# Attention by four heads at a time: 32-column value products and separate products with ones, in place of 64-column products by pairs of heads

### What does this kernel compute?

```python
# first attention
scores = jnp.einsum('bhqd,bhkd->bhqk', Q_, K_) / D_HEAD ** 0.5
scores = jnp.where(causal, scores, -1e9)
att = jnp.einsum('bhqk,bhkd->bhqd', jax.nn.softmax(scores, axis=-1), V_)
# ... residual, layer norm, feed-forward (512 -> 2048 -> 512), then the second attention
attn = jnp.einsum('bhnc,bhmc->bhnm', q, k) * SCALE
attn = jnp.where(attn_mask[:, None], -jnp.inf, attn)
x = jnp.einsum('bhnm,bhmd->bhnd', jax.nn.softmax(attn, axis=-1), v)
return x.reshape(B, N, C) @ proj_w + proj_b + query
```

### What does the change do?

The attention stage now takes four heads at a time, and works through 16 such quads, each in two halves of 512 queries. For each key block there are four value products of 32 columns, one for each 32-partition quarter of `acc`, and then four products of the same `probs` with a tile of ones, into the four quarters of `total`. ScalarE copies both out at the end of each half. The row maxima are taken in pieces of at most 512 columns, from three `s_bank` buffers of 512 columns (before: two of 1024), and joined by one more VectorE operation; `t_bank` has three buffers (before: two). The products of the maxima stand singly between the `t_bank` products. All loops over the steps are written out, and the units of maxima that the loops computed beyond the last step are gone. The look through the mask in the first attention moves from GpSimd to VectorE. The values lie in memory in rows of 512 bytes (before: 256).

```diff
-RING = 4
-SBANKS, TBANKS = 2, 2
-PROBS = 8
+RING = 3
+SBANKS, TBANKS = 3, 3
+PROBS = 4
...
-        vs = m.sb("vs", [P, 2, KB, 2, 2 * DH])
-        probs = m.sb("probs", [P, PROBS, CH])
+        vs = m.sb("vs", [P, 2, KB, HQ * DH])
+        probs = m.sb("probs", [P, PROBS, HQ, CH])
+        ones = m.sb("ones", [P, DH])
...
-        s_bank = m.ps("s_bank", [P, SBANKS, S])
+        s_bank = m.ps("s_bank", [P, SBANKS, CH])
         t_bank = m.ps("t_bank", [P, TBANKS, CH])
-        acc = m.ps("acc", [P, NCH, CH])
+        acc = m.ps("acc", [P, CH])
+        total = m.ps("total", [P, CH])
...
+            for g in range(N):
+                w = steps[g % NP][3]
+                if g >= PROBS:
+                    act.wait_ge(summed, g - PROBS + 1)
+                for h in range(HQ):
+                    u = HQ * g + h
+                    act.wait_ge(t_ready, u + 1)
+                    nc.scalar.activation(probs[:, g % PROBS, h, 0:w], t_bank[:, u % TBANKS, 0:w], ACT.Exp, scale=SCALE
+                                         ).then_inc(exps, 1)
+                if g and ends_half(g - 1):
+                    copy_acc(half_of(g - 1))
+                    copy_total(half_of(g - 1))
...
-                for h in range(2):
-                    last = nc.tensor.matmul(acc[2 * DH * h:2 * DH * (h + 1), hf, at:at + w], vs[:, r % 2, j, h, :],
-                                            probs[:, (2 * p + h) % PROBS, 0:w], start=j == 0, stop=True,
-                                            skip_group_check=True)
+                for h in range(HQ):
+                    last = nc.tensor.matmul(acc[DH * h:DH * (h + 1), at:at + w], vs[:, n % 2, j, h * DH:(h + 1) * DH],
+                                            probs[:, g % PROBS, h, 0:w], start=j == 0, stop=True, skip_group_check=True)
                 last.then_inc(used, 1)
...
+            def totals(g):
+                n, (hf, j, q0, w) = g // NP, steps[g % NP]
+                if starts_half(g) and g:
+                    pe.wait_ge(total_out, half_of(g))
+                at = q0 - hf * CH
+                for h in range(HQ):
+                    last = nc.tensor.matmul(total[DH * h:DH * (h + 1), at:at + w], ones[:, :], probs[:, g % PROBS, h, 0:w],
+                                            start=j == 0, stop=True, skip_group_check=True)
+                last.then_inc(summed, 1)
...
+            def program(masked):
+                for i in range(first):
+                    by_query(i, masked)
                 pe.wait_ge(row_ready, 1)
-                by_key(0, 0, 0, masked)
-                with pe.Fori(0, TURNS) as i:
-                    for r in range(SPB):
-                        todo, asked = maxima_schedule(r), 0
-                        for p in range(NP):
-                            while asked * NP < (p + 1) * (NS + 1) and asked < NS + 1:
-                                x, s = todo[asked]
-                                by_query(i, x, s, masked)
-                                asked += 1
-                            by_key(i, r + (p + 1) // NP, (p + 1) % NP, masked)
-                            values(i, r, p)
+                for h in range(HQ):
+                    by_key(0, h, masked)
+                for g in range(N):
+                    todo = list(asked[g])
+                    for h in range(HQ):
+                        if g + 1 < N:
+                            by_key(g + 1, h, masked)
+                        for i in todo[h * len(todo) // HQ:(h + 1) * len(todo) // HQ]:
+                            by_query(i, masked)
+                    values(g)
+                    totals(g)
```

More of the change, by code:

```diff
@@ L25 @@
 NCH = S // CH
-PAIRS = H // 2
-NSTEP = B * PAIRS
+HQ = 4
+QUADS = H // HQ
+NQ = B * QUADS
 KB = S // P
@@ L453, in _, with units_of, pieces @@
                             last.then_inc(rows_turned, 1)
-RING = 4
-SBANKS, TBANKS = 2, 2
-PROBS = 8
+RING = 3
+SBANKS, TBANKS = 3, 3
+PROBS = 4
 def attend(nc, tag, q, k, v, att, sums, mask=None, scan=None):
     causal = mask is None
-    SPB = RING if causal else 2 * PAIRS
-    TURNS = NSTEP // SPB
     ROWS = 3 * DH
[L479 to L494, removed]
+    HALVES = NCH * NQ
+    HT = CH // P
+    SCANS = 8
+    SCAN = B * KB // SCANS
+    steps = [(hf, j, q0, (hf + 1) * CH - q0) for hf in range(NCH) for j in range(KB)
+             for q0 in [max(hf * CH, j * P) if causal else hf * CH] if q0 < (hf + 1) * CH]
+    NP = len(steps)
+    N = NQ * NP
+    assert NP % 2 == 0
+    last_of_half = [max(p for p, x in enumerate(steps) if x[0] == hf) for hf in range(NCH)]
+    first_of_half = [min(p for p, x in enumerate(steps) if x[0] == hf) for hf in range(NCH)]
+    LOADS = (NCH + 1) * ROWS // DH * 16
+    def units_of(half):
+        hf = half % NCH
+        out = []
+        for t in ([3, 0, 2, 1] if causal else range(HT)):
+            for h in range(HQ):
+                w = (hf * HT + t + 1) * P if causal else S
+                out += [(half, h, t, c, c * CH, min(CH, w - c * CH)) for c in range((w + CH - 1) // CH)]
+        return out
+    def pieces(half):
+        return 1 if causal and half % NCH == 0 else 2
+    order = []
+    for half in range(HALVES):
+        units = units_of(half)
+        if half:
+            order += [units[0], (half - 1, "turn")] + units[1:]
+        else:
+            order += units
+    order.append((HALVES - 1, "turn"))
+    weight = [x[5] if x[1] != "turn" else 0 for x in order]
+    turn_at = [order.index((half, "turn")) for half in range(HALVES)]
+    unit_done = [max(i for i, x in enumerate(order) if x[0] == half and x[1] != "turn") + 1 for half in range(HALVES)]
+    first = turn_at[0] + 1
+    LEAD = sum(x[5] for x in units_of(1)) + 4 * CH
+    asked, at, cols, RAMP = [], first, 0, 3 * CH
+    done = sum(weight[:first])
+    for g in range(N):
+        n, p = divmod(g, NP)
+        cols += HQ * steps[p][3]
+        mine = []
+        goal = min(cols + LEAD, done + HQ * steps[p][3] + RAMP)
+        ahead = min(g + 3, N - 1)
+        must = turn_at[ahead // NP * NCH + steps[ahead % NP][0]]
+        while at < len(order) and (done < goal or at <= must):
+            mine.append(at)
+            done += weight[at]
+            at += 1
+        asked.append(mine)
+    assert at == len(order)
@@ L505, in attend @@
+        vs = m.sb("vs", [P, 2, KB, HQ * DH])
+        probs = m.sb("probs", [P, PROBS, HQ, CH])
+        att_sb = m.sb("att_sb", [P, 2, CH])
+        sum_sb = m.sb("sum_sb", [P, 2, CH])
+        ones = m.sb("ones", [P, DH])
+        unit_max = m.sb("unit_max", [P, 2, HQ * HT])
+        row_max = m.sb("row_max", [P, 2, HQ * HT])
+        neg_max = m.sb("neg_max", [HQ * HT, P], F32R)
         ident = m.sb("ident", [P, P])
@@ L543, in attend @@
         used = m.sem("used")
-        att_out = m.sems("att_out", NCH)
+        summed = m.sem("summed")
+        acc_out = m.sem("acc_out")
+        total_out = m.sem("total_out")
         att_stored = m.sems("att_stored", 2)
+        sum_stored = m.sems("sum_stored", 2)
         block = m.block()
[L548 to L557, removed]
@@ L559, in attend, with half_of, ends_half, starts_half @@
-        FIRST = [(0, s) for s in range(NS)] + [(1, 0), (0, "turn")] + [(1, s) for s in range(1, KB)]
+        def half_of(g):
+            return g // NP * NCH + steps[g % NP][0]
+        def ends_half(g):
+            return g % NP in last_of_half
+        def starts_half(g):
+            return g % NP in first_of_half
         @block.sync
         def _(sp):
[L563 to L575, removed]
-                for h in range(2):
[L577 to L583, removed]
@@ new lines, in load_qk @@
+            def load_qk(n):
+                rows = slice(n * HQ * DH, (n + 1) * HQ * DH)
+                for j, part in enumerate((0, 1, 0)):
+                    for hf in range(NCH):
+                        sp.dma_start(qs[j * DH:(j + 1) * DH, n % RING, hf, :, :].bitcast(FP32),
+                                     q[part][rows, hf * CH:(hf + 1) * CH].rearrange("(h d) n -> d h n", h=HQ)
+                                     ).then_inc(qk_loaded[n % RING], 16)
+                for j, part in enumerate((0, 0, 1)):
+                    sp.dma_start(ks[j * DH:(j + 1) * DH, n % RING, :, :].bitcast(FP32),
+                                 k[part][rows, :].rearrange("(h d) n -> d h n", h=HQ)).then_inc(qk_loaded[n % RING], 16)
@@ L584, in put_maxima, with load_v @@
+            def load_v(n):
+                sp.dma_start(vs[:, n % 2, :, :], v[n:n + 1, :, :].rearrange("a (j p) d -> p (a j) d", p=P)
+                             ).then_inc(v_loaded[n % 2], 16)
+            def put_maxima(half):
+                n, hf = divmod(half, NCH)
+                sp.wait_ge(s_free, turn_at[half] + 1)
+                sp.dma_start(qs[ROWS:ROWS + 1, n % RING, hf, :, :].bitcast(FP32).rearrange("a h (t n) -> a (h t) n", n=P),
                              neg_max[:, :].bitcast(FP32)).then_inc(neg_loaded, 16)
@@ new lines, in store_att, with store_sums @@
```

(228 more changed lines are left out.)

107 lines of the change are left out of this document (24 added, 83 removed).

### Where does the old version spend its time?

One profiled execution on the slowest core, in us unless ns is written; L12 is line 12 of the kernel. 1 busy time (PEld: TensorE's weight loads), 2 busy tenths in 40 slices (PEclk: granted clock), 3 DMA queues, 4 the chain that ended last, 5 costly groups with the idle time before them and its releaser, 6 DMA issues. The chain is left out here.

```text
span 3691.9 us, 48670 instructions
## 1 busy us (share of the span) xinstructions
PE 3323.3 (90%) x14548; PEld 1999.8 (54%) x14548; DVE 1934.7 (52%) x2241; ACT 1343.7 (36%) x2360; POOL 717.0 (19%) x350
## 2 busy tenths in 40 slices
PE   5999979999999927999999967299999999999957
PEld 4888854444444416878887856144444434444436
DVE  6556545545555555444444438465555555555543
ACT  1222214444444412222222222135555555555521
POOL 3313346100000011122222235330020020020025
PEclk8999979999999968999999988679999999999979
DMA  6566564444444332111111125622232232232259
GB/s 206 178 208 208 178 154 111 88 88 92 92 92 87 84 112 74 46 47 46 47 46 46 46 85 180 181 56 59 57 81 63 54 82 58 58 81 61 55 162 290
DMA packets 360733, 372.82 MB, mean 101 GB/s; under 512 B 225121, under 2 KB 264578, under 8 KB 360578
## 3 DMA queue, kind: packets, MB, share of 16 engines
q1 hardware_dynamic: 339522, 297.92, 31.8%
q0 software_dynamic: 21056, 72.92, 6.5%
HBM read 251.72 MB, written 118.49 MB: 100 GB/s over the span
## 5 line engine op out<-in xcount | busy, mean ns | idle before, releaser
L712 DVE TENSOR_REDUCE att_row_max<-att_s_bank 128x1 f32<-128x1024 f32 (+7 forms) x1072 | 1048.8, 990 | 859.1 <-PE att_s_bank L758 474.4
L692 ACT ACTIVATE att_probs<-att_t_bank 128x512 f32<-128x512 f32 (+3 forms) x1792 | 891.4, 549 | 974.9 <-PE att_t_bank L774 612.5
L793 PE MATMUL att_acc<-att_probs,att_vs 128*64 128x512 f32 (+3 forms) x3584 | 888.5, 574 | 0.0
L758 PE MATMUL att_s_bank<-att_ks,att_qs 96*128 96x512 f32 x1876 | 669.1, 442 | 83.9 <-issue 58.4
L758 PEld LDWEIGHTS att_s_bank<-att_ks,att_qs 96*128 96x128 f32 x1876 | 305.4, 196 | 699.8 <-issue 590.1
L774 PE MATMUL att_t_bank<-att_qs,att_ks 97*128 97x512 f32 (+3 forms) x1796 | 592.7, 405 | 0.0
L774 PEld LDWEIGHTS att_t_bank<-att_qs,att_ks 97*128 97x128 f32 x1796 | 337.4, 196 | 47.7 <-ACT att_probs L692 0.8
L793 PEld LDWEIGHTS att_acc<-att_probs,att_vs 128*64 128x64 f32 x3584 | 177.7, 135 | 252.1 <-issue 235.1
L1122 DVE CAST ffn_g_hi<-ffn_gelu 128x512 fp32r<-128x512 f32 x128 | 85.1, 665 | 356.0 <-ACT ffn_gelu L1035 355.6
L661 POOL TENSOR_SCALAR att_addend<-att_bits 128x8192 bf16<-128x8192 uint8 x5 | 104.5, 20903 | 821.0 <-DMA att_bits<-in_mask 821.0
L1035 ACT ACTIVATE ffn_gelu<-ffn_hid,ffn_b 128x512 f32<-128x512 f32 x128 | 88.0, 688 | 420.4 <-PE ffn_hid L1155 420.3
(11 more groups left out here) (141 smaller groups left out, 3906.0 us busy)
## 6 DMA issues: line engine op xcount, KB each, us to landing
att_qs<-scratch_q0h SPq DMA_DIRECT2D x70, 256.0 KB, 4.5
att_ks<-scratch_k0h SPq DMA_DIRECT2D x70, 256.0 KB, 6.0
att_qs<-scratch_q1h SPq DMA_DIRECT2D x70, 256.0 KB, 4.3
att_ks<-scratch_k1h SPq DMA_DIRECT2D x70, 256.0 KB, 6.0
att_vs<-scratch_v SPq DMA_DIRECT2D x132, 128.0 KB, 6.8
scratch_v<-proj_full SPq DMA_DIRECT2D x64, 256.0 KB
scratch_att<-att_att_sb SPq DMA_DIRECT2D x128, 128.0 KB
q_raw<-scratch_x POOLq DMA_DIRECT2D x10, 1024.0 KB, 9.8
```

The costliest lines, as they stand in the source:

```text
L692: nc.scalar.activation(probs[:, u % PROBS, 0:w], t_bank[:, u % TBANKS, 0:w], ACT.Exp, scale=SCALE).then_inc(exps, 1)
L712: nc.vector.tensor_reduce(row_max[:, r % 2, h * KB + t:h * KB + t + 1], s_bank[:, s % SBANKS, 0:w], AX.X, ALU.max).then_inc(s_free[s % SBA ...
L758: last = nc.tensor.matmul(to[:, k0:k1], qs[0:ROWS, r % RING, h, t * P:(t + 1) * P], ks[0:ROWS, r % RING, h, k0:k1], start=True, stop=True)
L793: last = nc.tensor.matmul(acc[2 * DH * h:2 * DH * (h + 1), hf, at:at + w], vs[:, r % 2, j, h, :], probs[:, (2 * p + h) % PROBS, 0:w], star ...
```

### How fast was the old version?

| what | value |
|---|---|
| time, median of 3 (lowest to highest) | 3693.23 us (3691.42 to 3696.34) |
| profiled execution, its span | 3691.9 us |
| busy: TensorE, VectorE, ScalarE, GpSimd | 3323.3, 1934.7, 1343.7, 717.0 us |
| maxima products (line 758) | 1876 matmuls, 669.1 us busy |
| value products (line 793) | 3584 matmul instructions, 888.5 us busy |
| exponentials (line 692) | 1792, 891.4 us busy |
| row maxima (line 712) | 1072, 1048.8 us busy |

### Faster or slower?

The kernel now needs 4.9% more time.

The changed kernel takes 3874.5 us (median of 4, 3869.1 to 3876.1) against 3692.3 us for the kernel before: a ratio of 1.0486, with an interval from 1.0473 to 1.0499. It is 182 us slower where 145 us less was forecast.

The account below looks back on a forecast made before the run. The prediction took TensorE to bound the kernel: about 100 us less in the second attention, 45 in the first, 20 at the starts, 20 given back for waits, so 3693 - 145 = 3548 us, between 3450 and 3640.

Parts of the forecast that it names:

- TensorE sets the pace; the arithmetic hardly changes: First attention: TensorE busy 100 of 100 us, VectorE and ScalarE half; the arithmetic streamed through TensorE was to hardly change.
- Four quarter products overlap as the two halves did: Attention blocks: four 32-column products overlap like two 64-column ones; values and sums of four heads about 2 x 0.9 us.
- Half the switches between kinds of product go, a block falls from 4.30 to 3.9 us: TensorE, four heads: 0.4 us less a block; about 100 us less in the second attention, 45 us in the first.
- The starts give some 20 us: Start of both attention stages: fewer maxima precede the first exponential, TensorE being half idle at half clock; some 20 us less.
- 20 us are given back for waits at the ends of halves: Ends of halves, where `acc` and `total` are single: waits there were allowed 20 us.
- The strongest way to the other side: Values and sums: quarter products overlap only two at a time, about 600 us more, kernel near 4150 us; slower given 0.12.

### Why was the prediction wrong?

The main cause of the measured outcome, 3874.5 us against 3692.3 us, is a wait that the change creates on a small transfer. The change takes four heads at a time in two halves, and the 8 KB of negated maxima of a quad's second half must reach the operands within the quad's short first half. SyncE issues them behind 3.5 to 4.0 MB of loads for the quads to come. In the first attention TensorE waited for them ahead of thirteen second halves, 117.6 us in sum, and worked at half clock for 12.7 us on average behind each wait. With that one transfer put ahead of the loads, and nothing else altered, all thirteen waits were gone and the kernel took 3680.9 us. With the maxima computed before the loads were issued, but sent behind them, the thirteen waits stayed (104.1 us in sum): it is the order of the transfers, not the computation.

The second cause is the schedule of the products from which the row maxima are taken. Its lead is six products of 512 columns too short (worked out from the schedule in the kernel: with four more than one half's products it forces six entries into one block, with ten it forces none), so in each half of the second attention one block gets nine of them and a transposition instead of four products, and the next gets none; the long block runs at the pace of VectorE's reductions. With the lead raised from 4 to 12 units of 512 columns, and the loads still first, the second attention fell from 1165 to 1035 us and the kernel took 3699.3 us.

Point by point:

- *TensorE sets the pace; the arithmetic hardly changes.* True of the ordinary block, and not of the stage: in the first attention TensorE stood idle and then worked at half clock. Its equal busy time (3323.3 us before, 3318.5 us after) hides this: with the transfer put first and the lead raised it is 3173.1 us, so the work itself had become cheaper, and at the lower clock it shows as more busy time.
- *Four quarter products overlap as the two halves did.* Right. The eight instructions of the values take 0.88 us and those of the sums 0.97 us, put at 0.98 us each in the sum. The 0.6 us that the prediction reads for one instruction is not in the rows that it names; it is the mean of the group (619 ns), and nothing rests on it.
- *Half the switches between kinds of product go, a block falls from 4.30 to 3.9 us.* The size is right: 3.93 us. That it is the switching is not shown, since no run changes the order of the products alone; of the 0.37 us, 0.20 us came in the scores (2.28 to 2.08 us) and 0.17 us in values and sums (2.02 to 1.85 us). With both causes taken away the second attention is 108 us shorter than before (forecast: about 100 us) and the first 39 us (forecast: about 45 us), starts and ends included. The kernel then takes 3552.5 us, against a forecast of 3548 us. That the sum comes so close is in part luck: without its shorter start the first attention gained some 28 us and not 45 us, and this shortfall is about the 20 us that were given back for waits and not spent on them.
- *The starts give some 20 us.* Right, though TensorE was not half idle there: it was busy for 24.6 of the 40 us, and 7.8 us of these lie ahead of its first product. From the first product to the first exponential the first attention takes 17.7 us (before: 28.9 us) and the second 23.9 us (before: 33.8 us), together 21 us less.
- *20 us are given back for waits at the ends of halves.* This is the step that failed. It looked for waits on the single accumulators, of which TensorE's list of waits has none, and put those on the maxima at nothing, without a reason. The waits were on the maxima: computed in a bunch, sent behind the loads. With the transfer put first and the lead raised, which take these waits and the half clock behind them away, the kernel took 3552.5 us and not 3874.5 us: they cost 322 us, sixteen times the allowance.
- *The strongest way to the other side* was named as products that overlap only two at a time, for about 600 us. Its own numbers give more: 2.02 us a block is 517 us over the 256 blocks of the second attention and some 290 us over the 192 of the first, which are three quarters as wide on average, so about 800 us. The products did overlap. The time did end on the other side, but by another way: the prediction compared the engines' work per block and never asked when the maxima of a half were due, nor what stood ahead of them in the queue.

### What carries over to other kernels?

When a change makes the steps larger, the loads at the start of a step grow, and every small transfer on which the next products depend is issued behind more bytes: read the issue order of the queue against the time at which each transfer is due, before summing engine work. A schedule that says "by then at the latest" needs a lead that makes the rule idle; when it acts, it puts all the missing work into one block, here at the pace of VectorE's reductions. An idle time on TensorE can cost more than its length: here waits of 117.6 us were taken away and the first attention became 184 us shorter, since the clock had fallen with each of them. For the same reason an equal busy time does not mean equal work.

### What did the runs show of the hardware?

- A transfer of 8 KB, issued by SyncE behind some 4 MB that it had issued in the 13 us before, let its waiter start only 7.8 us after its issue, and its issue itself came 5.6 us after its data were ready. SyncE's issue of the last of those loads took 6.35 us, where the others took about 0.45 us each. In later quads, which load no mask, the store that then follows the 3.5 MB of loads took 4.3 to 5.6 us to issue, and 0.53 us where only the values had been loaded ahead of it. The Trainium skill, DMA: Bandwidth & Descriptors, section Queues, rings and completion order, says that each DMA engine takes the descriptors of a ring in order; the trace agrees with that, since the wait ends when the loads have drained, and the same 8 KB issued ahead of the loads left no wait ahead of a second half.
- After the wait of 9.8 us TensorE's granted clock stayed at 0.50 from 861 to 874 us although it was busy for all of those 13 us; before the wait and from 876 us on it was 1.00. Behind the thirteen waits of this kind the half clock lasted 10.7 to 13.9 us. Over the first attention the mean was 0.98 before the change, 0.85 after it, and 0.97 with the transfer put first.
- Four 128x32 products in full precision, each of 512 columns, ran side by side in four quarters of the array: 0.88 us for eight instructions, where two 128x64 products took 1.01 us for four.
